# Reordering TensorE's work in the steps of a fused attention and feed-forward block

## What was changed

TensorE's order within a step becomes: output product 0, output product 1, W2 sums, xT transposes, head outputs, feed-forward output, scores; then latent and x2T transposes of the next step. These last three are moved behind the feed-forward output in the code, so that the loop's jump comes between the x2T transposes and q product 0 (before, it came ahead of the scores). The waits of the head outputs stand ahead of the last xT transpose, and those of the scores ahead of the last matmul of the feed-forward output. On VectorE a copy of 128x4 elements between statistics and aggregation is gone, and `g_low` (the low part of the feed-forward's g) runs between statistics and aggregation, where before it ran ahead of x1.

```diff
-            def ln_stats(b, tile_of, stats, bn_done, mean_var, var_ready):
-                for t in range(TILES):
-                    nc.vector.bn_stats(stats[:, t, :], tile_of(t)).then_inc(bn_done, 1)
-
-                wait_block(dve, bn_done, TILES, b)
-                nc.vector.tensor_copy(wait_copy[:, :, :], stats[:, :, 0:2])
-                for t in range(TILES):
-                    nc.vector.bn_aggr(mean_var[:, t, :], stats[:, t, :]).then_inc(var_ready, 1)
...
-            def g_low(b):
+            def g_low(b, s):
 
                 for t in range(TILES):
                     wait_half(g_hi, b, t)
+                    if t == 1 and live(s - 2):
+                        ln2_stats_done(s - 2)
...
             def ln2_stats(b):
                 wait_block(dve, x1_ready, TILES, b)
-                ln_stats(b, lambda t: x1[:, t, :], stats2, ln2_bn, mean_var2, ln2_var)
+                for t in range(TILES):
+                    nc.vector.bn_stats(stats2[:, t, :], x1[:, t, :]).then_inc(ln2_bn, 1)
+
+            def ln2_stats_done(b):
+                wait_block(dve, ln2_bn, TILES, b)
+
+            def ln2_aggregate(b):
+
+                for t in range(TILES):
+                    nc.vector.bn_aggr(mean_var2[:, t, :], stats2[:, t, :]).then_inc(ln2_var, 1)
...
-                if live(s - 3):
-                    g_low(s - 3)
                 if live(s - 2):
                     add_x1(s - 2, par)
+                    ln2_stats(s - 2)
+                if live(s - 3):
+                    g_low(s - 3, s)
+                elif live(s - 2):
+                    ln2_stats_done(s - 2)
                 if live(s - 2):
-                    ln2_stats(s - 2)
+                    ln2_aggregate(s - 2)
                 if live(s + 1):
                     split_lo(s + 1, xT_hi, xT[HI], xT[LO], xT_split, BANK_XT)
...
-            def transposes(src, bank, done):
+            def transposes(src, bank, done, waits_of_next=None):
 
                 for c in range(KC):
                     for t in range(TILES):
+                        if waits_of_next and (c, t) == (KC - 1, TILES - 1):
+                            waits_of_next()
...
-            def ffn_output(b, s, *bank_users):
+            def ffn_output(b, waits_of_next, *bank_users):
...
                     for w in (HI, LO):
-                        if (t, w) == (TILES - 1, LO):
-                            if live(s - 1):
-                                head_outputs_waits(s - 1)
-                            if live(s):
-                                scores_waits(s)
+                        if waits_of_next and (t, w) == (TILES - 1, LO):
+                            waits_of_next()
...
                 scores_waits(0)
-
-            def step(s, par):
+                scores_to_x2T(1, 1)
+
+            def scores_to_x2T(s, par):
+
                 if live(s - 1):
                     scores(s - 1)
                 if live(s):
                     latent(s)
                 if live(s - 3):
                     x2T_transposes(s - 3, 1 - par, (out_summed, TILES, s - 4), (oT_split, 2, s - 3))
+
+            def step(s, par):
+
                 if live(s):
                     q_product(s, 0)
...
                 if live(s - 2):
                     out_product(s - 2, 0, (s_centered, TILES, s - 1))
+                    out_product(s - 2, 1, (s_centered, TILES, s - 1))
                 if live(s - 3):
                     hidden_sums(s - 3, (oT_split, 2, s - 2))
-                if live(s - 2):
-                    out_product(s - 2, 1, (s_centered, TILES, s - 1))
                 if live(s + 1):
-                    xT_transposes(s + 1)
-                if live(s - 3):
-                    ffn_output(s - 3, s, (oT_split, 2, s - 2))
+                    xT_transposes(s + 1, lambda: head_outputs_waits(s - 1))
                 elif live(s - 1):
                     head_outputs_waits(s - 1)
                 if live(s - 1):
                     head_outputs(s - 1)
-                if live(s) and not live(s - 3):
+                if live(s - 3):
+                    ffn_output(s - 3, (lambda: scores_waits(s)) if live(s) else None, (oT_split, 2, s - 2))
+                elif live(s):
                     scores_waits(s)
+                if not isinstance(s, int) or s + 1 < STEPS - TAIL:
+                    scores_to_x2T(s + 1, 1 - par)
```

More of the change, by code:

```diff
@@ L115, in preln_block @@
         square_sum = sb("square_sum", [P, TILES])
-        wait_copy = sb("wait_copy", [P, TILES, 2])
         shift1 = sb("shift1", [P, TILES])
@@ L851, in tail @@
                 ln2_stats(f)
+                ln2_stats_done(f)
+                ln2_aggregate(f)
                 split_lo(f, x2T_hi, x2T[HI], x2T[LO], x2T_split, BANK_OT)
-                g_low(e)
+                g_low(e, STEPS + 2)
                 add_out(e, e % 2)
-                g_low(f)
+                g_low(f, STEPS + 2)
                 add_out(f, f % 2)
@@ L881, in transposes, with xT_transposes @@
                         last.then_inc(done, 1)
-            def xT_transposes(b):
+            def xT_transposes(b, waits_of_next=None):
                 wait_block(pe, xn_ready, TILES, b)
                 wait_bank(pe, (k_turned, TILES, b - 1))
-                transposes(xn, BANK_XT, xT_done)
+                transposes(xn, BANK_XT, xT_done, waits_of_next)
             def scores_waits(b):
@@ L1088, in tail @@
                 ffn_input(f, (s_ready, 1, e))
-                ffn_output(e, STEPS, (x2T_split, 2, f))
+                ffn_output(e, None, (x2T_split, 2, f))
                 hidden_sums(f, (out_summed, TILES, e))
-                ffn_output(f, STEPS, (out_summed, TILES, e))
+                ffn_output(f, None, (out_summed, TILES, e))
             pe.wait_ge(consts_set, 7)
```

## The program it belongs to

```python
q = x @ Wq + bq                       # 512 -> 512
kv = (x @ Wdown + bdown) @ Wup + bup  # 512 -> 128 -> 1024
k, v = jnp.split(kv.reshape(B, T, H, 2 * Dh), 2, axis=-1)   # H = 16, Dh = 32
q, k = apply_rope(q), apply_rope(k)
att = softmax(jnp.einsum('bthd,btgd->bthg', q, k) / jnp.sqrt(Dh), axis=-1)
out = jnp.einsum('bthg,btgd->bthd', att, v).reshape(B, T, D) @ Wout + bout

s = jnp.einsum('btd,dm->btm', x, Win) + bin_                # 512 -> 64
h = relu(s[..., None] * W1 + b1)                            # 64 x 16
g = jnp.einsum('btmh,mh->btm', h, W2) + b2
out = jnp.einsum('btm,md->btd', g, Wout) + bout             # 64 -> 512

x = x + attention(layernorm(x)); x = x + ffn(layernorm(x))
```

## The kernel as it stood

| | |
|---|---|
| median of 3 runs | 915.45 us (910.73 to 916.09) |
| profiled execution | 912.68 us, span 910.7 us |
| TensorE matmul busy | 842.3 us, 92% |
| VectorE busy | 759.0 us, 83% |
| GpSimd busy | 538.1 us, 59% |
| ScalarE busy | 530.6 us, 58% |
| mean granted TensorE clock | 0.978 of full speed |
| chain that ended last | PE 77%, DVE 9%, issue 6%, ACT 4%, POOL 3% |

### Profiler output for the unedited kernel

The page is one execution under the profiler, slowest core; times in us unless marked ns, Lnnn a source line. Parts: engine busy times, 40 slices in busy tenths (PEclk is TensorE's granted clock), DMA queues, the critical chain, the costliest instruction groups (busy, mean ns, idle before and its releaser), DMA issues.

```text
span 910.7 us, 30737 instructions
## 1 busy us (share of the span) xinstructions
PE 842.3 (92%) x12800; PEld 707.5 (78%) x12800; DVE 759.0 (83%) x1165; ACT 530.6 (58%) x1096; POOL 538.1 (59%) x527
## 2 busy tenths in 40 slices
PE   4878999999999999999999999999999999989765
PEld 3767778778888888888888888888888888878654
DVE  4697888988888899888888998888889988878642
ACT  5633655575665656756666566566665665644433
POOL 2576655657665666676656666665557666664330
PEclk9979999999999999999999999999999999999887
DMA  8322313223322332333233323332332233222101
GB/s 239 105 81 83 97 45 106 86 93 103 103 61 78 104 98 84 96 103 100 59 83 104 95 85 96 104 94 60 87 104 92 88 96 104 82 60 59 59 24 46
DMA packets 36120, 80.71 MB, mean 89 GB/s; under 512 B 13424, under 2 KB 13936, under 8 KB 36080
## 3 DMA queue, kind: packets, MB, share of 16 engines
q1 hardware_dynamic: 36080, 80.13, 29.7%
HBM read 38.16 MB, written 16.78 MB: 60 GB/s over the span
## 4 chain that ended last, share of the span: by engine, by line
PE 77%; DVE 9%; issue 6%; ACT 4%; POOL 3%; DMA 0%; DVEq 0%; POOLq 0%; ACTq 0%
PE ps L993 20%; PE ps L933 20%; PE ps L977 10%; PE ps L878 8%; PE ps L958 7%; PE ps L944 5%; DVE stats L681 3%; PE ps L916 2%; ACT out_tok L514 2%; PE ps L902 2%; DVE x L781 2%; POOL rstd L391 2%; PE ps L1011 2%; PE ps L1031 1%; DVE mean_var L686 1%
## 5 line engine op out<-in xcount | busy, mean ns | idle before, releaser
L399 POOL TENSOR_TENSOR k_col<-k_col,bk_col 128x1024 f32<-128x1024 f32 x32 | 77.2, 2411 | 116.8 <-DVE k_col L692 116.8
L552 ACT ACTIVATE h_ffn<-s_ffn,b_col,w_col 128x256 f32<-128x256 f32 x256 | 129.7, 589 | 2.9
L594 ACT ACTIVATE g_parts<-ps,b_col 64x128 fp32r<-64x128 f32 x64 | 23.2, 363 | 158.3 <-PE ps L958 157.5
L433 POOL TENSOR_TENSOR prob<-prob,p_rsum 128x512 f32<-128x512 f32 x64 | 66.7, 1063 | 75.7 <-DVE p_rsum L756 75.7
L514 ACT ACTIVATE out_tok<-x,shift,rstd 128x512 f32<-128x512 f32 x64 | 48.7, 808 | 67.0 <-POOL shift L393 67.0
L781 DVE TENSOR_TENSOR x<-ps,x_res 128x512 f32<-128x512 f32 x64 | 44.3, 692 | 40.1 <-PE ps L993 39.2
L399 POOL TENSOR_TENSOR q_col<-q_col,bq_col 128x1024 f32<-128x1024 f32 x32 | 76.0, 2375 | 2.4 <-DVE q_col L692 2.4
L399 POOL TENSOR_TENSOR v_col<-v_col,bv_col 128x1024 f32<-128x1024 f32 x32 | 77.0, 2405 | 0.0
L451 POOL TENSOR_TENSOR x1b<-x,bo_row 128x1024 f32<-128x1024 f32 x32 | 76.8, 2401 | 0.0
L443 POOL TENSOR_TENSOR x_res<-x_res,bo_row 128x1024 f32<-128x1024 f32 x32 | 76.4, 2387 | 0.0
L933 PE MATMUL ps<-wq_hi,xT_hi 128*128 128x512 f32 x256 | 75.4, 416 | 0.0
(11 more groups left out here) (116 smaller groups left out, 2244.8 us busy)
## 6 DMA issues: line engine op xcount, KB each, us to landing
x_tok<-in_L_attn_x_dram SPq DMA_DIRECT2D x32, 512.0 KB, 4.4
k_diag<-k_col SPq DMA_DIRECT2D x128, 128.0 KB, 2.4
x_res<-in_L_attn_x_dram SPq DMA_DIRECT2D x32, 512.0 KB, 5.1
out_dram<-out_tok SPq DMA_DIRECT2D x32, 512.0 KB, 3.0
p_diag<-pT SPq DMA_DIRECT2D x256, 32.0 KB, 2.0
h_ffn<-in_L_attn_Wq_dram SPq DMA_DIRECT2D x1, 1024.0 KB, 9.9
stage<-in_L_attn_Wout_dram SPq DMA_DIRECT2D x1, 1024.0 KB, 8.0
x1b<-in_L_attn_Wup_dram SPq DMA_DIRECT2D x1, 512.0 KB, 6.4
```

What stands on the lines that cost most here:

```text
L399: nc.gpsimd.tensor_tensor(v, v, bias_col[:, :].unsqueeze(1).to_broadcast([P, TILES * 32, H]), ALU.add).then_inc(ready, 1)
L552: last = nc.scalar.activation(h_ffn[:, n, :], s_ffn[:, :], ACT.Relu, bias=b1_col[:, n:n + 1], scale=w1_col[:, n:n + 1])
```

## A guess before measuring

TensorE was taken to bound the loop (busy 197.59 of 200 us). Savings of about 5.5 us in the loop, 4 to 5 in straight code and 0.5 in tail and fill made about 10.5, so 905.0 us, range 898 to 912.

## Measured

Run time went up by 9.2%.

The changed kernel took 1007.17 us (median of 4 runs, 994.37 to 1026.65) against 915.72 us for the kernel before, 91 us more, where 10.5 us less was forecast. The ratio of 1.0918 (95% interval 1.0835 to 1.1002) leaves out the two runs that lie more than 1.5% above the fastest (1011.21 us, the profiled one, and 1026.65 us) and goes by 994.37 and 1003.14 us, whose mean is 998.8 us, 83 us more than before.

A forecast was written before the change was run, and what follows sets the result against it.

The forecast's parts named there:

- the sum: Whole kernel: loop about 5.5 us, straight code 4 to 5 us, tail and fill 0.5 us; about 10.5 us saved.
- the jump costs about 0.15 us: Loop, ahead of the scores: the jump's cost of about 0.15 us an iteration was expected hidden behind the longer transposes.
- the forecast's slower case: Borders cost some 0.4 us over 32 steps, jump 0.5 us in 12 iterations: 929 us; chance of over 1% slower 0.03.
- the waits for xT_lo and out_tok: Loop, every second step: TensorE's waits of 0.18 and 0.23 us should vanish, saving 0.41 us an iteration.
- their chain starts 1.9 us earlier: Chain of x1, statistics, aggregation: starts about 1.9 us earlier with both output products ahead of the W2 sums.
- The output product no longer restarts behind the W2 sums: Loop: first four matmuls took 1.20 us against 1.10 for the next four; 0.1 us a step back.
- The stalls of small matmuls running dry: Straight code: feed-forward output between 256 small matmuls gives about 1 us of slack against 1.02 and 1.93 us idle.
- eight borders: Straight code: eight steps having both head outputs and scores, with 4 to 5 us saved over them.
- a shorter VectorE list gives nothing by its own length: Loop: VectorE has slack (178.66 of 200 us busy), so its shorter list saves only what TensorE waits for.

## Afterwards

### Why the prediction was wrong

The forecast was 905 us, 10.5 us faster; the kernel took 1007.17 us, 91 us slower (83 us by the runs that the ratio of 1.0918 goes by). The step that failed is the sum's silence on one new neighbour: moving the W2 sums next to the xT transposes was counted only as a gain, and the wait that it makes, about 90 us in all, had no term.

**The main cause, missed altogether: ScalarE's order.** Moving the W2 sums behind output product 1 puts them directly ahead of the xT transposes on TensorE. On ScalarE the list was left as it was: g_high, which reads those sums, then xn, which the transposes read, then the sums of the first layer norm. So everything behind g_high waits for the moved sums. TensorE stood about 2.44 us at the transposes of nearly every block (80.5 us of waits for xn in 30 places, the start's 10.9 among them, against 11.4 before). With that one move made in the kernel before, and nothing else, it took 1004.25 us, 90 us more than the 914.25 us of the kernel before beside it. The changed kernel with xn and the layer norm's sums ahead of g_high, and the loop's jump where it had been, took 888.70 us; the same kernel with ScalarE's old order took 977.66. That is 89 us for ScalarE's order. The prediction listed what TensorE waits for before the change, and asked of each wait whether it would go. It never asked which work on TensorE was hiding a chain of another engine. Output product 1, 2.9 us between the W2 sums and the transposes, had hidden the chain of g_high and xn, which makes TensorE wait 2.44 us where nothing stands beside it.

**That the jump costs about 0.15 us and would be hidden behind the longer transposes: wrong.** With the jump alone put back the kernel took 977.66 us, so its new place costs 29.5 us by the changed kernel's median and 21 us by the runs that its ratio goes by (16.1 us with xn ahead of g_high, 942.65 against 926.53, where the stalls were shorter and another wait hid part of them). Even the forecast's slower case had only 0.5 us in each of 12 iterations, 6 us. In the profiled execution 4 jumps of the loop stalled TensorE for 3.2 to 6.9 us before the q product, 18.8 us in all, with lower clock behind three of them. The instruction queue moved 39 packets during the loop against 1 before, nearly all at and behind the stalls. What decides that one position refetches and the other does not is open, and so is why only some jumps do. With the jump's place the loop's start moved too, by the 296 instructions of scores, latent and x2T transposes (148 matmuls and as many weight loads), and the two were not tried apart. The Trainium skill, page "Runtime: NRT & Kernel Launch", section "Instruction fetch mechanics", says that a taken branch to a target outside the pages at hand forces a fetch of the target page before work goes on, and that pages have 16 KB. The traces agree on the size (1.11 MB in 68 packets, 16.3 KB each) and on the stall in the changed kernel; the loop before jumped as often with one packet, so a jump alone does not bring the fetch.

**That the waits for xT_lo and out_tok, 0.41 us an iteration, vanish as their chain starts 1.9 us earlier: half wrong.** The wait for xT_lo nearly went (5.2 us before, 2.7 after, in 2 places instead of 13), but the one for out_tok did not: 8.7 us before, 7.0 after, in both with one wait of 5.5 us that every kernel has. With xn alone moved forward it was 1.25 to 1.32 us in most steps of the loop. VectorE's end of the chain was indeed early: in the changed kernel the aggregation ends at 459.5 us. GpSimd takes it up only at 464.21, as its list has the second layer norm behind neg_mean, which waits for ScalarE's sums behind g_high, and behind v's bias. Only with those sums moved too did the wait vanish from the loop.

**The parts that helped: more than forecast, in part by luck.** All parts but the jump save 26.6 us with ScalarE's old order (1004.25 us with the W2 sums moved alone, 977.66 with all but the jump), and 27 us, freed of it, against the kernel before (888.70 against 916.01 us beside it). The forecast had 10.5. The loop step is then 25.40 us (output product at 480.77 and at 506.17 us) against 26.07 before.

- Some 8 to 9 us of this come from 512-column matmuls that follow each other a little faster, which nobody had forecast and whose cause is open.
- The output product no longer restarts behind the W2 sums: in the changed kernel output product 1 starts with 1.08 us for four matmuls instead of 1.20, as said. But a new border came in its place. The eight xT transposes, now behind the W2 sums, take 1.02 us until the next group starts (462.86 to 463.88 us, in the kernel freed of both costs), where they took 0.79 before (499.35 to 500.14).
- The stalls of small matmuls running dry: the forecast counted eight borders, but the feed-forward output stands at only six of them. In the kernel freed of both costs these six stalls ahead of the scores fell from 11.1 to 5.8 us, about 0.9 us each, near the 1 us estimated. Those of the pipeline's start grew, so that all issue idle on TensorE fell by only 2.7 us (16.6 to 13.9).
- That a shorter VectorE list gives nothing by its own length was not tried alone. The 26.6 us that it lost were mostly the removed copy's waiting beside GpSimd.

**The clock was a result, not a cause.** It fell from 0.978 to 0.951 as TensorE began to pause in every step. With the waits for xn taken out it was at 0.973, and with the jump back too at 0.978. With the jump at its old place, ScalarE's old order brought 67 us more of waits for xn (80.4 against 13.7) and 16.6 us more matmul time (849.9 against 833.3); the jump's new place then added 11.6 us of matmul time (861.5).

So the account, by kernel times: the parts that help, -27 us; ScalarE's order, +89; the jump, +21 to +29.5; together +83 to +91, which is what was measured. The shares shift by up to 13 us with the order in which the parts are undone.

### What to carry to other kernels

When work moves on a saturated engine, list what stood between each producer and consumer that go through another engine, and measure that chain (here sums, g_high 0.75 us, xn 1.52 us) against the cover that is left. An engine with 8 us of idle time can still be the bottleneck if the first item of its fixed list waits for the moved result: reorder the other engines' lists with the change, so that what needs nothing of the moved work stands ahead of it. Follow the wait one engine further too, since here a second branch, through GpSimd, cost another 38 us (926.53 us with xn alone ahead of g_high and the jump back, 888.70 with the layer norm's sums ahead of it too).

### What the runs showed of the hardware

- The place of the loop's jump in its long body cost 16 to 30 us here: 32 instruction packets in the execution with the old place, 68 with the new one, and stalls of 3 to 7 us at some iterations only. Whether they come in every run is not shown: with the W2 sums back between the output products and the jump at its new place, the times were 936.86 to 942.88 us three times and 910.02 us once, and only the 942.88 us run was profiled.
- With a pause of TensorE of 2.44 us in every step, the granted clock dropped to its lower level (1.2 of 2.4 GHz) behind the pause in about every second to third step, and head outputs there took 1.9 to 2.06 us instead of 1.48 (granted clock 0.50 from 282.00 to 283.60 us, behind the pause at 280.68). Waits that TensorE has in the timeline are thus not the full price: 67 us of new waits for xn came with 16.6 us of slower matmuls.
- VectorE's copy of 128x4 elements ended with GpSimd's addition of 128x1024 whenever one ran beside it: 27 of the 32 copies, to within 0.04 us, in the kernel before and in the kernel with the W2 sums moved alone. Such a copy took 1.1 to 1.2 us in the first, where it began in the middle of the addition, and 2.3 us in the second, where it began with it; with no addition beside it, it took 0.17 us. The 32 copies were 32.8 us of busy time in the first and 64.0 us in the second. Busy time of VectorE can thus hold waiting for GpSimd that no list of waits shows. VectorE's and GpSimd's timelines of the second kernel:

```profile
521.24 2.33 DVE L684 COPY wait_copy<-stats 128x4 f32<-128x4 f32 x1
```

```profile
521.18 2.37 POOL L399 TENSOR_TENSOR v_col<-v_col,bv_col 128x1024 f32<-128x1024 f32 x1
```

- Full-clock matmuls of 512 columns followed each other a little faster in all kernels without the copied tile. Four in the output product start 0.93 us apart before and in the kernel with the W2 sums alone moved, and 0.915 us apart in the changed kernel and the five built from it, on the same chip too. TensorE's timeline of the kernel with the sums moved alone, and then of the one with the jump back:

```profile
512.48 1.09 PE L993 MATMUL ps<-wo_hi,oT_hi 128*128 128x512 f32 x4
513.42 1.09 PE L993 MATMUL ps<-wo_lo,oT_hi 128*128 128x512 f32 x4
```

```profile
585.41 1.08 PE L1002 MATMUL ps<-wo_hi,oT_lo 128*128 128x512 f32 x4
586.33 1.07 PE L1002 MATMUL ps<-wo_hi,oT_hi 128*128 128x512 f32 x4
```

Over the 64 such matmuls of a step that is about 0.3 us a step, or by estimate 8 to 9 us of the 27 that the helpful parts give. The 128x4 tile takes 16 bytes of each partition, so without it the tiles allocated behind it may lie elsewhere; whether that is the reason was not tried.
